# Sandwich kernel (landmark attention and a gated feed-forward), one core: the normalised x is made on ScalarE, and part two gets another order of stages

## The chip, the cores and the metric

One Trainium2 chip, of which the program uses one core. The metric is the device time in microseconds (us), the median of three executions. A separate execution is recorded by the profiler; its span is the time from its first to its last instruction.

## The reference, cut to what matters

```python
# x: (8, 2048, 256); 16 heads of 16; 64 landmarks (means of 32 tokens each)
x = x + layernorm(attn(layernorm(x), Wk, Wq, Wv, Wo, bo))
x = x + layernorm(ffn(layernorm(x), W_r, W_k, W_v, mu_r, mu_k))

def attn(x):                       # x is the normalised x
    k, q, v = heads(x @ Wk), heads(x @ Wq), heads(x @ Wv);  q = q / 4
    q_l, k_l = landmark_means(q), landmark_means(k)
    s1, s2, s3 = softmax(q k_l^T), softmax(q_l k_l^T), softmax(q_l k^T)
    out = s1 @ (pinv(s2, 6 iterations) @ (s3 @ v))
    return merge(out) @ Wo + bo

def ffn(x):                        # x_prev is x shifted by one token
    xr = mu_r * x + (1 - mu_r) * x_prev;  xk = mu_k * x + (1 - mu_k) * x_prev
    return sigmoid(xr @ W_r^T) * (square(relu(xk @ W_k^T)) @ W_v^T)

layernorm(x) = (x - mean) / sqrt(var + 1e-5)
```

## The kernel before

**Part one** (about the first 417 us) makes, for all eight batch elements, the landmarks, the softmax s2 and its pseudo-inverse. It also makes mean and variance of every token of x (`mv1`) and 1/std (`rstd1`), which stay in SBUF.

**Part two** makes everything else. It is cut into stages with short names; a stage belongs to a batch element b and, mostly, to a chunk c of 512 tokens (four chunks a batch element). The order of the stages is written out by hand in three lists: PRO (the start), BODY (repeated seven times, once for each batch element but the last), LAST. An entry ("N", 1, -1) is stage N of chunk 1 of the batch element before. Each engine (TensorE, VectorE, ScalarE, GpSimd, and SyncE with its DMA queue) runs through the same list and does its share of each stage, in that order and nothing else; semaphores make it wait for what the stage needs. So the list sets, on every in-order engine, what stands behind what. Stage X(c) loads a chunk of x, and these are the others:

| stage | TensorE, into which PSUM tiles | VectorE (V), ScalarE (S), GpSimd (G) |
|---|---|---|
| XA(c) | none | V: the normalised chunk, `xhat` |
| R | transposes of xhat, `bank` | S: xT high part, then V: low part |
| AQ, AK, AV | projections, `bank`, `acc`, `bank` | S: qh, kh, vv; V: ql, kl |
| B1, B2 | scores of landmarks and keys, `wide` | V: maxima, m3 |
| C1, C2 | scores of queries and landmark keys, `wide` | V: maxima, m1 |
| M | maxima turned, `bank` | V: m3m, then q_stack |
| FS(i), FV(i), i = 0..7 | scores `wide`, times v `acc` | S: exponentials e; V: sums uT |
| W, V | the landmark result | V: un; S: wbd |
| D | maxima turned, `bank` | S: m1T |
| E1, E2 | scores, `wide` | S: exponentials p |
| H | sums `bank` and products `acc` of p | S: logarithm and exponential of the sums, twice; V: oT |
| O | times Wo, `bank` | V: yy (with bias), its statistics |
| OA | none | S: the root; V: yy normalised; G: xm = yy + x |
| N, NA | none | N: V: statistics of xm. NA: S: the root; V: x2h |
| T, TA | transposes of x2h, `bank` | T: S: x2T; G: difference of neighbours. TA: V: xrT, xkT |
| GR, GB | times W_r, `bank` | S: the sigmoid sg, in two stages |
| GK, G2 | times W_k `acc`, times W_v `bank` | S: ka; V: ob |
| GS, GA | none | GS: V: statistics of ob. GA: S: the root; V: ob normalised; G: plus xm |

PSUM is the tight store: there are two `bank`, two `wide` and two `acc` tiles, and a stage uses both of its kind. TensorE can begin the next stage on a kind only when VectorE or ScalarE has drained the last one. "The root" of a normalisation is a pair of small ScalarE instructions (L351, L354) that first wait for the statistics from VectorE (L343); whatever stands behind them in ScalarE's order waits too. L335, L343 and L361 are lines of a helper class used by three normalisations, so the tile names tell them apart: norm_y (O, OA), norm_m (N, NA), norm_f (GS, GA).

Of the kernel before, what the change touches and what calls it, by code (L numbers as in the profile page):

```python
# [15 lines left out]
def sandwich(nc, x, Wk, Wq, Wv, Wo, bo, W_r, W_k, W_v, mu_r, mu_k, out):  # L16
# [23 lines left out]
    with ctx:  # L40
# [375 lines left out]
        PRO = [("R", 0), ("X", 2), ("X", 3), ("Q", 0), ("AK", 0), ("XA", 2),  # L416
# [3 lines left out]
        BODY = [("C1", 2, 0), ("R", 3, 0), ("GK", 1, -1), ("C2", 2, 0), ("O", 3, -1), ("B2", 2, 0), ("T", 2, -1),  # L420
# [1411 lines left out]
```

## Time and profile before

| | |
|---|---|
| median of three executions | 1852.48 us (1850.31 to 1857.23) |
| the profiled execution's own time | 1859.59 us |
| its span | 1857.9 us |
| TensorE busy (matmuls) | 1575.4 us, 85% |
| VectorE busy | 1370.3 us, 74% |
| ScalarE busy | 1041.2 us, 56% |
| GpSimd busy | 278.4 us, 15% |
| mean granted TensorE clock | 0.945 of full speed |

Part one ends at about 417 us. In part two stage M of the eight batch elements begins on VectorE at 487.5, 651.0, 821.4, 992.1, 1163.0, 1333.5, 1504.3 and 1680.3 us, so a batch element takes 170.5 to 171 us in the middle of the program. Busy shares are averages: what TensorE waits for between two matmuls decides.

### The profile page before, as it was taken

To read this page: it belongs to the slowest core of one execution; us is meant where nothing else is said; L and a number is where in the kernel's file an instruction comes from. 1 tells how busy PE (TensorE), PEld (TensorE's weight loads), DVE (VectorE), ACT (ScalarE), POOL (GpSimd) and SP (SyncE) were. 2 spreads that over 40 slices of the span, in tenths; PEclk is the share of its full clock that TensorE was granted. 3 is DMA by queue.
4 is the path that set the end of the run, shared out by engine and by line. 5 is a ranking of instruction groups with operands and counts; after the bars stand their busy time and mean duration, and the time that the engine had idled before them with its cause. 6 is when DMAs were issued, how large, how long until landed. Compare 5 with 4: busy or idle time off the path is not lost. (4 is left out here: it accounts for less than half of the span.)

```text
span 1857.9 us, 50685 instructions
## 1 busy us (share of the span) xinstructions
PE 1575.4 (85%) x21132; PEld 1087.1 (59%) x21132; DVE 1370.3 (74%) x3068; ACT 1041.2 (56%) x1663; POOL 278.4 (15%) x163
## 2 busy tenths in 40 slices
PE   4778888787689889899889998998989899988885
PEld 2768767773455564465456555644655565546453
DVE  6887777777558966895797579668947975795475
ACT  1689769972354465455545554654455455535452
POOL 5200020000001111121111111111211121110122
PEclk9789989998899999999999999999999999999898
DMA  8300100002211312131322122221213211221111
GB/s 272 97 5 4 60 22 29 3 26 67 72 41 42 73 54 56 50 80 34 92 54 58 50 58 69 58 55 50 73 41 92 54 51 55 61 58 33 36 35 35
DMA packets 125844, 104.66 MB, mean 56 GB/s; under 512 B 30513, under 2 KB 123569, under 8 KB 125617
## 3 DMA queue, kind: packets, MB, share of 16 engines
q1 hardware_dynamic: 125616, 101.42, 19.5%
q8 instruction: 169, 2.77, 0.6%
q14 instruction: 59, 0.48, 0.1%
HBM read 56.23 MB, written 19.92 MB: 41 GB/s over the span
## 5 line engine op out<-in xcount | busy, mean ns | idle before, releaser
L938 ACT ACTIVATE p<-wide 128x1024 f32<-128x1024 f32 x128 | 124.0, 1021 | 123.0 <-PE wide L1717 122.3
L1265 DVE TENSOR_REDUCE m<-wide 128x16 f16<-128x1024 f32 x128 | 150.6, 1218 | 39.9 <-PE wide L1601 39.6
L1777 PE MATMUL bank<-wrT,xrT 128*128 128x256 f32 x512 | 139.5, 433 | 43.8 <-ACT vv L904 35.9
L915 ACT ACTIVATE e<-wide 128x1024 f32<-128x1024 f32 x128 | 124.5, 1021 | 79.6 <-PE wide L1634 68.3
L1257 DVE TENSOR_REDUCE m<-wide 128x2 f32<-128x1024 f32 x128 | 150.0, 1215 | 2.9 <-PE wide L1581 2.9
L1777 PEld LDWEIGHTS bank<-wrT,xrT 128*128 128x128 f32 x512 | 109.4, 219 | 68.9 <-issue 39.8
L753 POOL TENSOR_TENSOR ob<-ob,xm 128x1024 f32<-128x1024 f32 x32 | 77.0, 2406 | 480.6 <-DVE ob L361 480.6
L1757 PE MATMUL bank<-wo,oT 128*128 128x256 f32 x512 | 120.9, 390 | 6.2 <-DVE xT L1225 3.6
L747 POOL TENSOR_TENSOR xkT<-x2T 128x1024 f32<-128x1024 f32 x32 | 60.7, 1897 | 430.5 <-ACT x2T L963 430.5
L1787 PE MATMUL acc<-xkT,wkT 128*128 128x512 f32 x256 | 118.8, 608 | 7.1 <-DVE xkT L1338 7.1
L737 POOL TENSOR_TENSOR xm<-yy,xres 128x1024 f32<-128x1024 f32 x32 | 78.2, 2443 | 307.0 <-DVE yy L361 163.9
L1799 PE MATMUL bank<-wvT,ka 128*128 128x256 f32 x512 | 119.3, 387 | 0.8 <-ACT x2T L963 0.4
L1757 PEld LDWEIGHTS bank<-wo,oT 128*128 128x128 f32 x512 | 96.4, 193 | 25.7 <-issue 8.3
L1799 PEld LDWEIGHTS bank<-wvT,ka 128*128 128x128 f32 x512 | 96.5, 192 | 16.2 <-issue 2.3
L1301 DVE TENSOR_TENSOR oT<-acc,oT 128x512 f32<-128x512 f32 x64 | 42.2, 682 | 81.3 <-ACT oT L949 81.1
L1653 PE MATMUL acc<-e,vv 128*17 128x64 f32 x4096 | 76.4, 222 | 25.5 <-ACT e L915 21.7
L971 ACT ACTIVATE sg<-bank 128x512 f32<-128x512 f32 x64 | 38.1, 597 | 104.4 <-PE bank L1777 84.9
L1543 PE MATMUL acc<-xT,w 128*128 128x512 f16 x384 | 92.1, 391 | 1.7 <-DVE xT L1225 1.7
L1543 PE MATMUL bank<-xT,w 128*128 128x512 f16 x384 | 89.4, 383 | 3.8 <-ACT x2T L963 1.9
L1565 PE MATMUL bank<-w,xT 128*128 128x256 f16 x768 | 89.2, 273 | 4.0 <-ACT x2T L963 2.8
L1653 PEld LDWEIGHTS acc<-e,vv 128*17 128x17 f32 x4096 | 61.1, 98 | 43.0 <-issue 25.8
L1565 PEld LDWEIGHTS bank<-w,xT 128*128 128x128 f16 x768 | 72.9, 98 | 21.0 <-issue 5.3
(284 smaller groups left out, 3796.9 us busy)
## 6 DMA issues: line engine op xcount, KB each, us to landing
x1in<-in_L_attn_x SPq DMA_DIRECT2D x8, 2048.0 KB, 8.3
xin<-in_L_attn_x SPq DMA_DIRECT2D x32, 512.0 KB, 4.2
k_stack<-kh SPq DMA_DIRECT2D x256, 64.0 KB, 2.0
xres<-in_L_attn_x SPq DMA_DIRECT2D x32, 512.0 KB, 4.1
out<-ob SPq DMA_DIRECT2D x32, 512.0 KB, 5.1
k_stack<-kl SPq DMA_DIRECT2D x128, 64.0 KB, 2.0
q_stack<-landmarks SPq DMA_DIRECT2D x192, 4.0 KB, 1.6
inverse<-X SPq DMA_DIRECT2D x8, 256.0 KB, 2.0
```

The costliest lines, as they stand in the source:

```text
L737: g.tensor_tensor(xm[c % 3][:, :, :], yy[:, :, :], xres[:, :, :], ALU.add).then_inc(xm_made, 1)
L915: sc.activation(e3[w][:, :], wide[w][:, :], ACT.Exp).then_inc(wide_drained[w], 1)
L938: sc.activation(p1[:, 2 * j:2 * j + 2, :], wide[w][:, :].rearrange("p (a n) -> p a n", a=2), ACT.Exp).then_inc(wide_drained[w], 1)
L1257: v.tensor_reduce(m3[:, 2 * j:2 * j + 2, c], wide[j % 2][:, :].rearrange("p (a n) -> p a n", a=2), AX.X, ALU.max).then_inc(wide_drained[j ...
L1265: v.tensor_reduce(m1[:, tiles, 2 * w:2 * w + 2, :].rearrange("p t q x -> p q t x"), wide[w][:, :].rearrange("p (q t x m) -> p q t x m", q= ...
L1543: ins = mm(dst[o][:, :], w16[:, w, wt, k, o * P:(o + 1) * P], xT[:, xt, k, :], start=(i == 0), stop=(i == len(TERMS) - 1))
L1565: ins = mm(bank[j][:, t * A:(t + 1) * A], xT[:, xt, k, tok], w16[:, 2, wt, k, :], start=(i == 0), stop=(i == len(TERMS) - 1))
L1653: ins = mm(acc[k][32 * q:32 * q + HS + 1, j * M:(j + 1) * M], vv[:, 2 * i + w, h, :], e3[w][:, h * M:(h + 1) * M], start=(w == 0 and j == ...
L1757: ins = mm(dst, oT[:, k, tok], wo[:, k, :], start=(k == 0), stop=(k == KB - 1))
L1777: ins = mm(bank[j][:, t * A:(t + 1) * A], xrT[:, k, tok], wrT[:, k, :], start=(k == 0), stop=(k == KB - 1))
L1787: ins = mm(acc[o][:, :], wkT[:, k, o * P:(o + 1) * P], xkT[:, k, :], start=(k == 0), stop=(k == KB - 1))
L1799: ins = mm(bank[j][:, t * A:(t + 1) * A], ka[:, k, tok], wvT[:, k, :], start=(k == 0), stop=(k == KB - 1))
```

## The change

VectorE no longer makes `xhat`. In part one it makes, once for each batch element, `shift1` = -mean/std (one instruction on 128x16). ScalarE then makes xhat = x * rstd1 + shift1, four instructions a chunk, one for each 128 tokens, with scale and bias read from SBUF for each token. The first two chunks are made on ScalarE at the end of its part one. And the lists PRO, BODY and LAST are written anew, for all engines: the same stages, another order. PRO shrinks from 30 entries to 12 and BODY begins at another point of the cycle.

```diff
+        shift1 = [sb(f"shift1{n}", [P, L // P]) for n in range(B)]
...
+        shift_made = sem("shift_made")
...
-        PRO = [("R", 0), ("X", 2), ("X", 3), ("Q", 0), ("AK", 0), ("XA", 2),
+        PRO = [("R", 0), ("AQ", 0), ("AK", 0), ("X", 2), ("Q", 0), ("K", 0),
...
+            def stage_XA(at, b, c):
+                if b or c >= 2:
+
+                    u = (at["R", c - 2] if c >= 2 else at["R", c + 2, 1]).bank
+                    for k in range(KB):
+                        act.wait_ge(bank_full[k], u + 1)
+                act.wait_ge(x_in[c % 2], 16 * (b * 2 + c // 2 + 1))
+                act.wait_ge(shift_made, B)
+                for t in range(NT):
+                    ins = sc.activation(xhat[c % 2][:, t, :], xin[c % 2][:, t, :], ACT.Identity,
+                                        bias=shift1[b][:, c * NT + t:c * NT + t + 1],
+                                        scale=rstd1[b][:, c * NT + t:c * NT + t + 1])
+                ins.then_inc(x_applied, 1)
...
+                v.scalar_tensor_tensor(out=shift1[n][:, :], in0=mv1[n][:, :, 0], scalar=-1.0, in1=rstd1[n][:, :],
+                                       op0=ALU.mult, op1=ALU.mult).then_inc(shift_made, 1)
...
-            def stage_XA(at, b, c):
-                if b or c >= 2:
-
-                    u = (at["R", c - 2] if c >= 2 else at["R", c + 2, 1]).bank
-                    for k in range(KB):
-                        dve.wait_ge(bank_full[k], u + 1)
-                dve.wait_ge(x_in[c % 2], 16 * (b * 2 + c // 2 + 1))
-                for t in range(NT):
-                    ins = v.tensor_scalar(xhat[c % 2][:, t, :], xin[c % 2][:, t, :], mv1[b][:, c * NT + t, 0:1],
-                                          rstd1[b][:, c * NT + t:c * NT + t + 1], ALU.subtract, ALU.mult)
-                ins.then_inc(x_applied, 1)
```

**Place A: behind stage O of chunk 1.** VectorE, before, from NA(0) behind O(1) on: x2h is NA(0), ql and kl are AQ(1) and AK(1) of the next batch element, the two m<-wide are B2(0) and B1(1), xrT and xkT are TA(0), yy is OA(1).

```order
L361 TENSOR_SCALAR x2h<-xm,norm_m_mv,norm_m_rstd 128x256 x4
L1232 SCALAR_TENSOR_TENSOR ql<-bank,qh 128x512 x2
L1257 TENSOR_REDUCE m<-wide 128x2 x2
L1238 SCALAR_TENSOR_TENSOR kl<-acc,kh 128x512 x2
L1338 SCALAR_TENSOR_TENSOR xrT<-xkT,mu,x2T 128x512 x2
L1338 SCALAR_TENSOR_TENSOR xkT<-xkT,mu,x2T 128x512 x2
L1344 COPY x2T<-x2T 128x2
L361 TENSOR_SCALAR yy<-yy,norm_y_mv,norm_y_rstd 128x256 x4
L1257 TENSOR_REDUCE m<-wide 128x2 x2
```

VectorE, with the change, the same place; m<-wide 128x2x2x4 is C2(0), norm_m is N(1):

```order
L362 TENSOR_SCALAR x2h<-xm,norm_m_mv,norm_m_rstd 128x256 x4
L1244 SCALAR_TENSOR_TENSOR ql<-bank,qh 128x512 x2
L1269 TENSOR_REDUCE m<-wide 128x2 x2
L1250 SCALAR_TENSOR_TENSOR kl<-acc,kh 128x512 x2
L1277 TENSOR_REDUCE m<-wide 128x2x2x4 x2
L362 TENSOR_SCALAR yy<-yy,norm_y_mv,norm_y_rstd 128x256 x4
L1350 SCALAR_TENSOR_TENSOR xrT<-xkT,mu,x2T 128x512 x2
L1350 SCALAR_TENSOR_TENSOR xkT<-xkT,mu,x2T 128x512 x2
L1356 COPY x2T<-x2T 128x2
L336 BN_STATS norm_m_st<-xm 128x6 x4
L344 BN_AGGR norm_m_mv<-norm_m_st 128x2 x4
L1269 TENSOR_REDUCE m<-wide 128x2 x2
```

Between O(1) and the maxima of B1(1), VectorE now has C2(0) and N(1) as well, and OA(1) stands directly ahead of TA(0). TensorE, with the change, behind O(1) and E2(2): AQ(1), B2(0), AK(1), T(0), D(3), C2(0), AV(1), B1(1); then come the 16 matmuls of H(2), R(2), and B2(1).

```order
L1555 MATMUL bank<-xT,w 128x512 x12
L1593 MATMUL wide<-kh,q_bd 128x512 x4
L1555 MATMUL acc<-xT,w 128x512 x12
L1778 MATMUL bank<-ident,x2h 128x128 x8
L1705 MATMUL bank<-ident,m 4x128 x16
L1613 MATMUL wide<-kA_bd,qh 128x128 x16
L1577 MATMUL bank<-w,xT 128x256 x24
L1593 MATMUL wide<-kh,q_bd 128x512 x4
```

Before, TensorE's next stage on `wide` behind B1(1) was C1(1), behind H(2) and D(3); now it is B2(1), behind H(2) and R(2).

**Place B: behind stage O of chunk 2.** ScalarE, before: the last of H(3), the roots of GA(0) and NA(2), then AV(2) (vv), which drains `bank` for GR(1) (sg):

```order
L947 ACTIVATE oT<-bank 128x512
L949 ACTIVATE oT<-oT 128x512
L351 ACTIVATE norm_f_ln<-norm_f_mv 128x4
L354 ACTIVATE norm_f_rstd<-norm_f_ln 128x4
L351 ACTIVATE norm_m_ln<-norm_m_mv 128x4
L354 ACTIVATE norm_m_rstd<-norm_m_ln 128x4
L904 ACTIVATE vv<-bank 128x32x16 x2
L971 ACTIVATE sg<-bank 128x512 x2
```

ScalarE, with the change: GR(1), the root of GA(0), XA(3), the root of NA(2), then H(3) (oT), which drains `bank` for R(3) (xT), and GK(1) (ka):

```order
L996 ACTIVATE sg<-bank 128x512 x2
L352 ACTIVATE norm_f_ln<-norm_f_mv 128x4
L355 ACTIVATE norm_f_rstd<-norm_f_ln 128x4
L888 ACTIVATE xhat<-xin,shift,rstd 128x256 x4
L352 ACTIVATE norm_m_ln<-norm_m_mv 128x4
L355 ACTIVATE norm_m_rstd<-norm_m_ln 128x4
L972 ACTIVATE oT<-bank 128x512
L974 ACTIVATE oT<-oT 128x512
L972 ACTIVATE oT<-bank 128x512
L974 ACTIVATE oT<-oT 128x512
L908 ACTIVATE xT<-bank 128x512 x2
L1006 ACTIVATE ka<-acc 128x512 x2
```

The root of NA(2), which waits for N(2) on VectorE, stood ahead of AV(2) and now stands ahead of H(3). The rest of the lists says, in the stages' names: with the change VectorE has AK(0), GS(3), C1(0), H(0), B1(0) in a row, while TensorE has AK(0), C1(0), H(0), B1(0); M is followed on TensorE directly by FS(0), where before C1(3) and G2(2) stood between; and T(3) stands behind GR(2), FV(1) and FS(2), with GA(1) directly ahead of NA(3) on VectorE.

## Rows read from the trace of the kernel before

**Rows 1.** The page: busy time of each engine, us and share of the span.
```profile
PE 1575.4 (85%) x21132; PEld 1087.1 (59%) x21132; DVE 1370.3 (74%) x3068; ACT 1041.2 (56%) x1663; POOL 278.4 (15%) x163
```

**Rows 2.** Stretches: length, busy PE, PEld, DVE, ACT, POOL; clock, DMA share, GB/s.
```profile
417.00:487.00 70.00, 50.08 (x352) 26.35 (x352) 51.17 (x64) 18.80 (x32) 3.06 (x6) 0.83 0.28 67
1163.00:1333.50 170.50, 153.98 (x1651) 97.82 (x1650) 129.44 (x285) 90.96 (x151) 26.59 (x12) 0.97 0.23 61
```

**Rows 3.** Groups of TensorE, 651 to 1504 us: busy, mean ns, idle before, releaser.
```profile
L1777 PE MATMUL bank<-wrT,xrT 128*128 128x256 f32 x320 | 86.1, 429 | 25.7 <-ACT vv L904 25.7
...
L1653 PE MATMUL acc<-e,vv 128*17 128x64 f32 x2560 | 46.7, 220 | 14.1 <-ACT e L915 10.9 <-issue 3.2
...
L1601 PE MATMUL wide<-kA_bd,qh 32*128 32x128 f16 x640 | 16.1, 216 | 6.8 <-DVE m L1257 6.8
```

**Rows 4.** Timeline of TensorE, 1072 to 1128 us: start, duration, engine, line.
```profile
1072.96 2.76 PE L1543 MATMUL bank<-xT,w 128*128 128x512 f16 x12
1075.66 0.40 PE L1581 MATMUL wide<-kh,q_bd 32*128 32x512 f16 x4
...
1078.58 1.04 PE L1766 MATMUL bank<-ident,x2h 128*128 128x128 f32 x8
...
1083.06 1.09 PE L1736 MATMUL bank<-p,ones_pair 128*32 128x512 f32 x8
...
1086.52 0.33 PE L1693 MATMUL bank<-ident,m 128*4 128x128 f16 x8
...
1089.10 0.41 PE L1601 MATMUL wide<-kA_bd,qh 32*128 32x128 f16 x16 [1.37 <-DVE m L1257]
...
1127.94 5.37 PE L1777 MATMUL bank<-wrT,xrT 128*128 128x256 f32 x16 [5.12 <-ACT vv L904]
```

**Rows 5.** Timeline of VectorE, 1072 to 1087 us.
```profile
1072.09 0.69 DVE L1309 TENSOR_TENSOR yy<-bank,bo_all 128x512 f32<-128x512 f32 x1 [0.96 <-PE bank L1757]
1072.87 1.41 DVE L335 BATCH_NORM_STATS2 norm_y_st<-yy 128x6 f32<-128x256 f32 x4
1074.45 0.38 DVE L343 BATCH_NORM_AGGREGATE norm_y_mv<-norm_y_st 128x2 f32<-128x6 f32 x4 [0.17 <-DVE norm_y_st L335]
1074.74 1.35 DVE L361 TENSOR_SCALAR x2h<-xm,norm_m_mv,norm_m_rstd 128x256 f32<-128x256 f32 x4
1076.01 1.29 DVE L1232 SCALAR_TENSOR_TENSOR ql<-bank,qh 128x512 f16<-128x512 f32 x2
1077.21 2.35 DVE L1257 TENSOR_REDUCE m<-wide 128x2 f32<-128x1024 f32 x2
1079.47 1.28 DVE L1238 SCALAR_TENSOR_TENSOR kl<-acc,kh 128x512 f16<-128x512 f32 x2
...
1083.80 1.41 DVE L1338 SCALAR_TENSOR_TENSOR xkT<-xkT,mu,x2T 128x512 f32<-128x512 f32 x2
...
1085.31 1.38 DVE L361 TENSOR_SCALAR yy<-yy,norm_y_mv,norm_y_rstd 128x256 f32<-128x256 f32 x4
```

**Rows 6.** Timeline of ScalarE at the long wait.
```profile
1118.41 0.63 ACT L949 ACTIVATE oT<-oT 128x512 f32<-128x512 f32 x1
...
1126.87 0.21 ACT L351 ACTIVATE norm_m_ln<-norm_m_mv 128x4 f32<-128x4 f32 x1 [4.23 <-DVE norm_m_mv L343]
```

**Rows 7.** Busy time in the long wait and just behind it.
```profile
1122.80:1127.80 5.00, 0.02 (x1) 0.00 (x0) 4.79 (x14) 0.90 (x4) 0.00 (x0) 1.00 0.08 11
1127.80:1131.20 3.40, 3.26 (x8) 2.66 (x9) 3.40 (x7) 0.48 (x1) 0.00 (x0) 0.52 0.07 11
```

**Rows 8.** Timelines of VectorE and GpSimd at 1131 us.
```profile
1131.41 3.42 DVE L361 TENSOR_SCALAR x2h<-xm,norm_m_mv,norm_m_rstd 128x256 f32<-128x256 f32 x4
...
1131.58 2.45 POOL L753 TENSOR_TENSOR ob<-ob,xm 128x1024 f32<-128x1024 f32 x1 [12.16 <-DVE ob L361]
```

**Rows 9.** Groups of VectorE and ScalarE over the whole program.
```profile
L1207 DVE TENSOR_SCALAR xhat<-xin,mv,rstd 128x256 f32<-128x256 f32 x128 | 58.5, 522 | 12.1 <-DMA xin<-in_L_attn_x 11.9 <-issue 0.2
...
L801 ACT ACTIVATE lm<-qlT 128x256 f16<-128x256 f32 x8 | 3.3, 418 | 0.2
```

More of the change, by code:

```diff
@@ L408, in sandwich @@
         fin_out = [sem(f"fin_out{i}") for i in range(2)]
-        PRO = [("R", 0), ("X", 2), ("X", 3), ("Q", 0), ("AK", 0), ("XA", 2),
[3 rows of a table removed]
-        BODY = [("C1", 2, 0), ("R", 3, 0), ("GK", 1, -1), ("C2", 2, 0), ("O", 3, -1), ("B2", 2, 0), ("T", 2, -1),
[19 rows of a table removed]
-        LAST = [("C1", 2, 0), ("R", 3, 0), ("GK", 1, -1), ("C2", 2, 0), ("GO", 0, -1), ("O", 3, -1), ("KC", 2, 0),
[18 rows of a table removed]
+        PRO = [("R", 0), ("AQ", 0), ("AK", 0), ("X", 2), ("Q", 0), ("K", 0),
+               ("AV", 0), ("C1", 0), ("R", 1), ("B1", 0), ("X", 3), ("XA", 2)]
+        BODY = [("KC", 0, 0), ("N", 0, -1), ("E1", 2, -1), ("O", 1, -1), ("NA", 0, -1), ("E2", 2, -1), ("AQ", 1, 0),
[19 rows of a table added]
+        LAST = [("N", 0, -1), ("E1", 2, -1), ("NA", 0, -1), ("O", 1, -1), ("E2", 2, -1), ("AQ", 1, 0), ("D", 3, -1),
[26 rows of a table added]
         USES = {"R": (1, 0, 0), "AQ": (1, 0, 0), "AK": (0, 0, 1), "AV": (1, 0, 0), "B1": (0, 1, 0), "B2": (0, 1, 0),
@@ L869, in _ @@
                 step[key[0]](*key[1:])
+            def stage_XA(at, b, c):
[10 more added lines that the diff above has]
+                ins.then_inc(x_applied, 1)
+            for c in range(2):
+                stage_XA(None, 0, c)
             act.wait_ge(p_pool, len(pool_steps))
@@ L998, in stage_GA @@
                 norm_f.root(act, n, c)
-            part2_program(act, {"GB": stage_GB, "R": stage_R, "AQ": stage_AQ, "AK": stage_AK, "AV": stage_AV, "V": stage_V,
+            part2_program(act, {"XA": stage_XA, "GB": stage_GB, "R": stage_R, "AQ": stage_AQ, "AK": stage_AK, "AV": stage_AV, "V": stage_V,
                                 "D": stage_D, "FS": stage_FS, "E1": lambda at, b, c: scores(at, c, 0),
@@ L1197, in _ @@
                 step[key[0]](*key[1:])
-            def stage_XA(at, b, c):
-                if b or c >= 2:
-                    u = (at["R", c - 2] if c >= 2 else at["R", c + 2, 1]).bank
-                    for k in range(KB):
-                        dve.wait_ge(bank_full[k], u + 1)
-                dve.wait_ge(x_in[c % 2], 16 * (b * 2 + c // 2 + 1))
-                for t in range(NT):
-                    ins = v.tensor_scalar(xhat[c % 2][:, t, :], xin[c % 2][:, t, :], mv1[b][:, c * NT + t, 0:1],
-                                          rstd1[b][:, c * NT + t:c * NT + t + 1], ALU.subtract, ALU.mult)
-                ins.then_inc(x_applied, 1)
-            for c in range(2):
-                stage_XA(None, 0, c)
             dve.wait_ge(p_pool, len(pool_steps))
@@ L1369, in _ @@
             v.memset(x2T[:, :, 0:1], 0.0).then_inc(carry, 1)
-            part2_program(dve, {"R": stage_R, "TA": stage_TA, "XA": stage_XA, "OA": stage_OA,
+            part2_program(dve, {"R": stage_R, "TA": stage_TA, "OA": stage_OA,
                                 "NA": stage_NA, "GA": stage_GA, "AQ": stage_AQ, "AK": stage_AK, "FV": stage_FV,
```

85 rows, old and new, of tables (BODY, LAST, PRO) are left out of this document.

## The prediction

> **What bounds the kernel now.** I read the page first: TensorE is busy 85% of the span, VectorE 74%, ScalarE 56% [rows 1]. Shares over the whole program hide the parts, so I then cut the trace into stretches, at stage M of each batch element. In a middle batch element of 170.5 us TensorE's matmuls cover 154.0, VectorE works 129.4, ScalarE 91.0, GpSimd 26.6 [rows 2]. So TensorE sets the pace, and only what ends one of its waits is worth time: 16.5 us in a batch element, and what the clock costs on top. VectorE is no bound on the average, but it is in places, since it serves its list in order.
>
> Third, I looked for those waits by groups of TensorE instructions over five batch elements. One place holds a third: the matmuls of GR waited 25.7 us, 5.1 in each. C1 and C2 waited 6.8, or 1.4, and FV waited 10.9, or 2.2, for exponentials [rows 3]. The timeline says where: 5.12 us ahead of GR(1), 1.37 ahead of C1(1) [rows 4]. The first wait is named for ScalarE's vv, stage AV(2), but the cause is further back. The root of NA(2) stands ahead of AV(2) in ScalarE's order, and it sat 4.23 us until VectorE had the statistics of N(2) [rows 6]. In those 5.0 us TensorE did nothing and VectorE worked 4.79 [rows 7]: VectorE was late there, and one of the stages that made it late is XA(3). The wait costs twice: in the 3.4 us behind it the granted clock was 0.52 [rows 7], half of 2.4 GHz, so that GR(1) took 5.37 us, about 1.7 more than the 3.7 that full clock would give.
>
> **The removed work.** xhat is 128 instructions of 522 ns on the mean, 58.5 us in all [rows 9]; in a batch element 16, or 8.4 us. A tensor_scalar of this shape, four in a row, takes 1.35 [rows 5], so a third of the 8.4 is something else. The rows show it on x2h, a stage of the same form: 3.42 us instead of 1.35, while GpSimd ran an addition of 2.45 [rows 8]. VectorE stands still for about what is left of such an addition. xhat no longer meets this.
>
> **The added work on ScalarE.** No row has a ScalarE instruction with scale and bias for each token. The nearest is lm, 128x256 from SBUF: 418 ns [rows 9]; four make 1.7 us. Bounds: not under 4 x 0.21 = 0.8 (an instruction with hardly any data [rows 6]), not over the 4 x 0.63 = 2.5 of twice the columns [rows 6]. I take 1.7, or 6.7 in a batch element, on an engine with 79.5 us free [rows 2]. What hides it is TensorE's work; where a ScalarE stage is waited for, it shows, and that is a rival below. By the Trainium skill, page "ScalarE: Activation LUTs", section "What ACT_TABLE_LOAD costs", such an instruction takes 186 ns plus 0.833 ns an element plus 93 ns for each pointer operand, and neighbours overlap by 93 ns; by it the stage would take about 2.1 us, an estimate, where the row gives 1.7. The same page, "Rules for kernel authors", says to use VectorE for multiplications and additions. That speaks against the move if ScalarE were the scarce engine; the rows say that it is not.
>
> The shift in part one is eight instructions on 128x16; statistics gathered four in 0.38 us [rows 5] give 0.1 each, a whole 128x512 addition 0.69 bounds it above [rows 5]: 0 to 5.5 us, and 1 of it likely, mostly under waits of VectorE. I take 0.
>
> **The new order, place A.** Count from TensorE's end of O(1). VectorE, from its second addition on: addition and statistics 2.65 us (1072.09 to 1074.74), NA(0) 1.27, AQ(1) 1.2, B2(0) 2.26, AK(1) 1.28 [rows 5]. Now come C2(0), of the same size as B, 2.3; OA(1) 1.3; TA(0), two pairs and a copy, 2.85; N(1) 1.87 (as 1072.87 to 1074.74); B1(1) 2.35. That is 19.3. OA(1) releases GpSimd's xm just as TA(0) starts; by rows 8 TA(0) then stands still for some 1.7. Sum 21.0. TensorE meanwhile: E2 0.9, AQ 2.7, B2 0.3, AK 2.6, T 1.0, D 1.2 with its wait, C2 0.35, AV 2.7, B1 0.35, H 3.5, R like T 1.0 [rows 4]: 16.6. B2(1) needs both wide tiles that B1(1) filled, so it ends at 21.2 instead of 17.0, a wait of 4.2. GK(0) behind it needs the acc tiles that VectorE's H(2) drains after B1(1): 0.4 more. Place A costs **4.6**; C1(1), the 1.4 of before, goes.
>
> **Place B.** Count from the end of O(2). VectorE: 2.65, GS(0) 1.87, OA(2) 1.3, B1(2) 2.3, GA(0) 1.3, N(2) 1.87 [rows 5], sum 11.3. Then ScalarE: the root 0.45, logarithm, exponential, logarithm of H(3) 1.9 [rows 6], and the second half of R(3) 0.5: 14.2. TensorE: AV 2.7, B1 0.35, GR 3.7, H 3.5, B2 0.35, R 1.0 [rows 4] = 11.6. The wait is **2.6**, and the 5.1 ahead of GR(1) is gone. XA(3), 1.7 on ScalarE, ends before N(2) and costs nothing. XA(3) on VectorE would have made it 1.35 to 3.4 longer.
>
> **Places C and D.** C: behind AK(0) VectorE has kl (1.3), GS(3) 1.87, C1(0) 2.3 [rows 5] = 5.5 until B1(0) finds wide free; TensorE has C1 0.35 and H 3.5 [rows 4]: **1.7**. D: FS(0) directly behind M waits for q_stack, an instruction of 0.7, about 0.8. T(3) waits for NA(3): VectorE behind M has q_stack 0.8, OA 1.3, GS 1.9, N 1.9, FV 0.6, GA 1.3, then NA(3) that stands still under GpSimd's addition, 3.3 [rows 5, 8]: 11.1, and 0.6 more since N(3) waits for xm. TensorE has 10.8 (FS 1, D 0.5, FV, FS, GR, FV, FS at 1.1, 1, 3.7, 1.1, 1, plus 1.4 of waits at FS(0) and FV(0)). T(3) waits 0.9 to 1.0. Together **1.8**. In the FS and FV row, D(0) and R(0) now stand between FS and FV where FV waited most; of the 2.2 [rows 3] I take off **1.0**.
>
> **The sum.** A batch element: -5.1 - 1.4 - 1.0 + 4.6 + 2.6 + 1.7 + 1.8 = +3.2 us. Two waits long enough for half clock were there before, and two (A, B) are there now: 0. From M of the first to M of the seventh are six such intervals: +19. The start, where VectorE works 51.2 of 70 us and TensorE 50.1 [rows 2], loses two XA and one C stage on VectorE: 2 x 1.35 + 2.3 = 5, so -5. LAST is another list, with the same kinds of waits; I put it at 0, plus or minus 10. Together +14. The profiled execution, 1859.6 us with a span of 1857.9, then has a span of 1872. It ran 7 over the median of 1852.5, so the median becomes **1867**, 0.8% slower.
>
> **Rivals.**
> - **The relief reaches TensorE (faster).** VectorE loses 8.4 us of 129.4. If places A, C and D do not wait, because VectorE gets there with work already done, the batch element loses the 5.1 and 1.4, 1.7 or more of half clock, 1.0 in FV, and keeps 2.6: -6.6, times six, -5: 1808. If half of A, C, D shows (4.1), -2.5 times six, -5: 1832. For it: the 5.1 is the largest wait and VectorE is its cause. Against: A counts from an event on TensorE, so VectorE cannot be ahead there. It decides when A, C and D together stay under 4.9 us (8.1 less the 3.2). Its middle is 1820, chance 0.33.
> - **Waits move, the sum stays.** The 10.7 of new waits absorb each other to about the 7.5 that go, since a stage behind a long wait finds the other engines ready: six times 0, less 5, and LAST's uncertainty: 1843 to 1861, chance 0.21.
> - **ScalarE is late.** XA(2) stands ahead of the exponentials of E2(1), and so ahead of H(1). At 2.5 us, all on the path, with XA(0) and XA(1) showing too: 3 to 5 us in each of seven batch elements on top of the forecast, 1888 to 1902. Against: 79.5 us free. Chance 0.07. The skill page's 2.1 us would make it 0.4 more a stage.
> - **The forecast**, 1862 to 1885 around 1867: 0.39.
>
> About 0.5% (9 us, 1843 to 1862) is what a measurement of this kernel can tell from no change. Faster is the first rival, 0.33; same the second, 0.21; slower the forecast and ScalarE, 0.46. The range for 8 in 10 reaches from inside the first rival, 1812, to the ScalarE case, 1892; the forecast's own is 1856 to 1883.
>
> **What would show it.** In the changed trace: xhat on ScalarE near 0.42 us each; VectorE busy about 8 us less a batch element; GR(1) without the long wait; new waits of TensorE at B2(1) (about 4, named for VectorE's m) and at R(3) (2 to 3, for ScalarE's oT), each with half clock behind; 1.7 at B1(0), 0.9 at T(3); batch elements of 174 instead of 170.6 us. If B2(1) waits under 2 us, the count of place A is wrong and the kernel is faster. If the tail from the last M on differs from 177.5 us by over 10, LAST decides, which I left at 0.

## The result, and the profile after

The changed kernel takes 1851.5 us in the median of 20 runs (1840.6 to 1856.9), the kernel before 1858.8 on the same chip (20 runs, 1848.2 to 1867.6). The ratio is 0.9955, interval 0.9938 to 0.9973: 0.45% faster. The forecast was 0.8% slower, 1.0078.

The page's row of busy times, to be held against [rows 1]:

```profile
PE 1575.8 (85%) x21132; PEld 1080.3 (58%) x21132; DVE 1340.7 (72%) x2948; ACT 1106.4 (60%) x1791; POOL 280.0 (15%) x163
```

VectorE lost 29.6 us, not the 58.5 of xhat, ScalarE gained 65.2, and TensorE has the same work. The span of the profiled execution fell from 1857.9 to 1853.5, 4.4 of the 7.2 us between the medians.

I cut both traces at stage M of each batch element. First stretches of the kernel before that are not in [rows 2] (length, busy PE, PEld, DVE, ACT, POOL, then the granted clock): start of part two, first batch element, and the last two stretches.

```profile
410.00:487.50 77.50, 52.73 (x429) 28.67 (x425) 58.10 (x78) 19.40 (x33) 3.06 (x6) 0.85 0.29 71
487.50:651.00 163.50, 141.99 (x1586) 89.53 (x1586) 116.00 (x242) 81.67 (x131) 17.62 (x8) 0.95 0.22 56
...
1504.30:1680.30 176.00, 158.03 (x1656) 100.39 (x1656) 132.94 (x288) 91.26 (x154) 26.59 (x12) 0.95 0.21 55
1680.30:1857.90 177.60, 135.32 (x1358) 89.96 (x1357) 96.79 (x252) 82.44 (x135) 38.57 (x16) 0.91 0.11 35
```

The same stretches of the changed kernel, and two of its middle ones:

```profile
410.00:480.80 70.80, 51.04 (x415) 27.86 (x410) 50.05 (x60) 30.81 (x57) 2.62 (x6) 0.88 0.34 85
480.80:645.70 164.90, 142.79 (x1570) 88.55 (x1570) 104.75 (x206) 86.56 (x141) 15.53 (x7) 0.92 0.21 55
...
819.60:993.60 174.00, 156.72 (x1652) 98.26 (x1650) 127.16 (x267) 99.21 (x166) 27.05 (x12) 0.95 0.22 58
...
1168.60:1339.40 170.80, 153.14 (x1652) 97.25 (x1650) 127.16 (x267) 99.30 (x166) 29.00 (x12) 0.97 0.23 60
...
1509.90:1676.40 166.50, 146.39 (x1636) 92.35 (x1634) 122.70 (x266) 94.41 (x158) 26.60 (x12) 1.00 0.20 52
1676.40:1853.50 177.10, 142.06 (x1410) 93.00 (x1410) 107.52 (x281) 87.21 (x144) 38.56 (x17) 0.95 0.12 37
```

A stretch is made up of TensorE's idle time and the time that its matmuls cover, so each change splits in two, in us. "Waits" is the idle time ahead of all of TensorE's instructions, summed over the trace; "matmuls" is the time that they cover (PE in the rows; the six middle stretches were taken one by one, and summed); "rest" is what the two leave over:

| stretch | length before, after | change | waits | matmuls | rest |
|---|---|---|---|---|---|
| start, to the first M | 77.5, 70.8 | -6.7 | -4.9 | -1.7 | -0.1 |
| first to seventh M | 1016.8, 1029.1 | +12.3 | +5.5 | +7.0 | -0.2 |
| seventh M to the end | 353.6, 343.6 | -10.0 | -4.8 | -4.9 | -0.3 |

The matmuls are the same in both kernels, but one stage GR (16 matmuls, 3.7 us) stands ahead of the seventh M in the old lists (368 of GR's matmuls between the first M and the seventh, 144 behind it) and behind it in the new ones (352 and 160). So like for like the matmuls of the middle took 10.7 us longer and those of the end some 9 us less: the granted clock fell from 0.96 to 0.95 in the middle and rose at the end. Length times what the clock lacks of 1.00 would give about 15 and 16 us for the two. That is too much, since part of the lower clock falls into waits, where no matmul runs: in the middle of the changed kernel 6.6 of its 51.2 us.

So the batch elements did get longer, by 2.1 us each. The end of the program, which I had put at 0, gave back nearly all of it, and there more by faster matmuls than by waits: the clock of 0.95 and 0.91 became 1.00 and 0.95.

The start holds a piece of part one. From the first matmul on xhat to the first M it is 70.6 us before and 65.3 after, 5.3 less; the other 1.4 stand ahead of it, where the work is all but the same. That first matmul comes between 406.4 and 419.1 us in the sixteen traces of this document, so a few us between two spans mean nothing by themselves.

Groups of TensorE over five batch elements, 645.7 to 1509.9 us, to be held against [rows 3]:

```profile
L1799 PE MATMUL acc<-xkT,wkT 128*128 128x512 f32 x162 | 84.6, 670 | 0.4
L1789 PE MATMUL bank<-wrT,xrT 128*128 128x256 f32 x320 | 73.9, 384 | 0.0
...
L1646 PE MATMUL wide<-q_stack,k_stack 97*128 97x128 f16 x640 | 45.2, 220 | 14.5 <-DVE m L1277 10.2 <-DVE q_stack L1291 4.3
...
L1665 PE MATMUL acc<-e,vv 128*17 128x64 f32 x2560 | 44.5, 220 | 5.4 <-ACT e L940 3.4 <-issue 2.0
...
L1548 PE MATMUL bank<-ident,xhat 128*128 128x128 f32 x160 | 26.1, 301 | 15.7 <-ACT oT L972 11.2 <-ACT m1T L956 3.7
L1778 PE MATMUL bank<-ident,x2h 128*128 128x128 f32 x160 | 22.8, 280 | 7.3 <-DVE x2h L362 6.0 <-ACT sg L996 1.3
L1593 PE MATMUL wide<-kh,q_bd 32*128 32x512 f16 x160 | 21.9, 411 | 26.6 <-DVE m L1269 20.9 <-DVE m L1277 5.6
```

GR waits for nothing now (25.7 before). The waits that came divide by five: B2(1) 20.9 / 5 = 4.2, B1(0) 5.6 / 5 = 1.1, R(3) 11.2 / 5 = 2.2, FS(0) 4.3 / 5 = 0.9, T(3) 6.0 / 5 = 1.2. The other 10.2 us of the FS row, 2.0 a batch element, are waits of FS for the maxima of C stages between them; before they were 0.4. GK's matmuls stand behind the wait of B2(1) and take 670 ns on the mean, where the kernel before had:

```profile
L1787 PE MATMUL acc<-xkT,wkT 128*128 128x512 f32 x160 | 72.4, 594 | 0.0
```

GR went the other way, from 429 to 384 ns.

### The profile page after: what moved, and what is told of

The parts are those of the page before. It is cut to its first block and busy times, and to the rows that moved or that the text cites. A ratio compares the mean times of both kernels' runs of the same rounds, so it can differ in the third digit from the quotient of the medians.

```text
span 1853.5 us, 50725 instructions
## 1 busy us (share of the span) xinstructions
PE 1575.8 (85%) x21132; PEld 1080.3 (58%) x21132; DVE 1340.7 (72%) x2948; ACT 1106.4 (60%) x1791; POOL 280.0 (15%) x163
## 3 DMA queue, kind: packets, MB, share of 16 engines
q8 instruction: 169, 2.77, 0.6%
## 5 line engine op out<-in xcount | busy, mean ns | idle before, releaser
L940 ACT ACTIVATE e<-wide 128x1024 f32<-128x1024 f32 x128 | 124.5, 1020 | 71.4 <-PE wide L1646 70.6
L1799 PE MATMUL acc<-xkT,wkT 128*128 128x512 f32 x256 | 134.4, 674 | 7.4 <-DVE xkT L1350 7.0
L1789 PE MATMUL bank<-wrT,xrT 128*128 128x256 f32 x512 | 118.2, 384 | 1.6 <-DVE xrT L1350 1.6
L1789 PEld LDWEIGHTS bank<-wrT,xrT 128*128 128x128 f32 x512 | 94.9, 190 | 20.3 <-issue 4.9
L1555 PE MATMUL bank<-xT,w 128*128 128x512 f16 x384 | 98.9, 412 | 5.4 <-DVE xT L1237 4.7
L1244 DVE SCALAR_TENSOR_TENSOR ql<-bank,qh 128x512 f16<-128x512 f32 x64 | 43.3, 687 | 81.8 <-ACT qh L914 81.7
L1006 ACT ACTIVATE ka<-acc 128x512 f32<-128x512 f32 x64 | 38.1, 596 | 107.6 <-PE acc L1799 107.3
L1577 PE MATMUL bank<-w,xT 128*128 128x256 f16 x768 | 94.0, 282 | 3.9 <-ACT m1T L956 3.6
L1799 PEld LDWEIGHTS acc<-xkT,wkT 128*128 128x128 f32 x256 | 53.3, 219 | 69.9 <-issue 61.2
L1646 PE MATMUL wide<-q_stack,k_stack 97*128 97x128 f16 x1024 | 73.0, 221 | 21.2 <-DVE m L1277 14.2
L1321 DVE TENSOR_TENSOR yy<-bank,bo_all 128x512 f32<-128x512 f32 x64 | 43.7, 686 | 64.5 <-PE bank L1769 64.5
```

The lines of the kernel that those rows point to most:

```text
L940: sc.activation(e3[w][:, :], wide[w][:, :], ACT.Exp).then_inc(wide_drained[w], 1)
L1555: ins = mm(dst[o][:, :], w16[:, w, wt, k, o * P:(o + 1) * P], xT[:, xt, k, :], start=(i == 0), stop=(i == len(TERMS) - 1))
L1577: ins = mm(bank[j][:, t * A:(t + 1) * A], xT[:, xt, k, tok], w16[:, 2, wt, k, :], start=(i == 0), stop=(i == len(TERMS) - 1))
L1789: ins = mm(bank[j][:, t * A:(t + 1) * A], xrT[:, k, tok], wrT[:, k, :], start=(k == 0), stop=(k == KB - 1))
L1799: ins = mm(acc[o][:, :], wkT[:, k, o * P:(o + 1) * P], xkT[:, k, :], start=(k == 0), stop=(k == KB - 1))
```

## Places A and B in the changed trace

TensorE at place A and B of one batch element:

```profile
1102.48 0.61 PE L1593 MATMUL wide<-kh,q_bd 32*128 32x512 f16 x2 [3.75 <-DVE m L1269]
1103.53 0.61 PE L1593 MATMUL wide<-kh,q_bd 32*128 32x512 f16 x2 [0.43 <-DVE m L1269]
1104.21 5.32 PE L1799 MATMUL acc<-xkT,wkT 128*128 128x512 f32 x8
...
1141.77 2.18 PE L1548 MATMUL bank<-ident,xhat 128*128 128x128 f32 x8 [2.03 <-ACT oT L972]
```

VectorE ahead of it, and GpSimd's addition at the same time:

```profile
1093.01 1.37 DVE L362 TENSOR_SCALAR yy<-yy,norm_y_mv,norm_y_rstd 128x256 f32<-128x256 f32 x4
1094.30 3.54 DVE L1350 SCALAR_TENSOR_TENSOR xrT<-xkT,mu,x2T 128x512 f32<-128x512 f32 x2
1097.76 1.40 DVE L1350 SCALAR_TENSOR_TENSOR xkT<-xkT,mu,x2T 128x512 f32<-128x512 f32 x2
1099.19 0.17 DVE L1356 COPY x2T<-x2T 128x2 f32<-128x2 f32 x1
1099.27 1.40 DVE L336 BATCH_NORM_STATS2 norm_m_st<-xm 128x6 f32<-128x256 f32 x4
...
1101.15 2.32 DVE L1269 TENSOR_REDUCE m<-wide 128x2 f32<-128x1024 f32 x2
```

```profile
1094.51 2.77 POOL L745 TENSOR_TENSOR xm<-yy,xres 128x1024 f32<-128x1024 f32 x1 [2.44 <-issue]
```

OA(1) ends, GpSimd starts xm, and TA(0)'s first pair takes 3.54 us where the second takes 1.40; statistics and then B1(1) follow in order, and B2(1) sits until the first maximum of B1(1) is done. This is the row of events that the forecast counted.

The group rows say where VectorE's relief went:

```profile
L888 ACT ACTIVATE xhat<-xin,shift,rstd 128x256 f32<-128x256 f32 x128 | 66.0, 590 | 0.0
...
L1350 DVE SCALAR_TENSOR_TENSOR xrT<-xkT,mu,x2T 128x512 f32<-128x512 f32 x64 | 59.8, 976 | 10.6 <-POOL xkT L755 10.6
L362 DVE TENSOR_SCALAR yy<-yy,norm_y_mv,norm_y_rstd 128x256 f32<-128x256 f32 x128 | 59.2, 525 | 3.0 <-ACT norm_y_rstd L355 2.9
```

In the kernel before, xrT had 50.3 us (828 ns) and yy 45.1 (417 ns). They grew by 9.5 and 14.1 us: the standing still beside GpSimd did not go away with xhat, other stages now meet it.

## The experiments

Each ratio is to the kernel before on the same chip, with its interval. Unless said, a kernel is the changed one with the edit shown.

### 1. The order alone, and the engine alone

The first kernel is the kernel before (xhat on VectorE) with the new lists, the second the changed kernel with the old lists.

```diff
 e1: PRO, BODY, LAST of the change; XA stays in VectorE's code
 e2: PRO, BODY, LAST of before;     XA in ScalarE's code
```

> The three new lists, with xhat still made on VectorE as before the change. Theory 1 (TensorE's waits decide, and VectorE's share of XA matters only where a waited stage stands behind it): the new lists put XA(0) and XA(1) on VectorE between C1(2) and B2(3), ahead of M, where the changed kernel has no wait, and XA(3) behind N(2), where it costs nothing at R(3). So M waits 1 to 3 us in each batch element, the waits at B2(1) (4.2) and R(3) (2.3) stay, and the kernel is 0.5 to 1.5% slower than the one before the change. Rival (VectorE's total load decides): VectorE's xhat is 58.5 us in all, so the kernel is slower than the changed one by most of that, 2.5 to 3.5% over the one before.

> The three lists of before, with xhat made on ScalarE. Theory 1: the wait of 5.1 us ahead of GR(1) has XA(3) (3.4 us on VectorE) in its cause, so it falls to 1.7 to 3.7 us and the other waits stay: 1.5 to 3.5 us in each of six or seven batch elements and some half clock, ratio 0.983 to 0.993. Then the new lists take back what the move gave. Rival (the lists bring the gain, the move brings nothing because ScalarE is late with 2.1 us a stage in the old lists): ratio 0.998 or over, and the wait ahead of GR(1) stays over 4 us or new waits for ScalarE's exponentials appear.

Measured: e1 1883.5 us, 1.0156 (1.0122 to 1.0189), just over theory 1's 1.5% and far from the rival's 2.5. e2 1865.3 us, 1.0078 (1.0047 to 1.0110), as its rival had it. Each half alone makes the kernel slower, together they make it faster. In the new lists the engine is worth 1.0156 to 0.9955, 2.0%; in the old ones it costs 0.8%. In e1 B2(1) waits the same 4.2 us as in the changed kernel, so that wait is not VectorE's share of xhat. What xhat costs on VectorE there is new waits at B1(3) 1.0 and M 0.6, and 0.3 more at R(3).

Why e2 lost shows in ScalarE's timeline:

```profile
1026.12 2.06 ACT L882 ACTIVATE xhat<-xin,shift,rstd 128x256 f32<-128x256 f32 x4
1028.75 2.08 ACT L882 ACTIVATE xhat<-xin,shift,rstd 128x256 f32<-128x256 f32 x4 [0.57 <-DMA xin<-in_L_attn_x]
1030.73 1.91 ACT L934 ACTIVATE e<-wide 128x1024 f32<-128x1024 f32 x2
```

and in TensorE's, which needs those exponentials:

```profile
1032.78 0.62 PE L1720 MATMUL wide<-m1T,neg_sel 4*128 4x512 f16 x4 [3.40 <-ACT e L934]
```

XA(1) and XA(2) stand ahead of the exponentials of FS(7). GR(1) gained what was expected (5.1 to 2.4), and E1(0) took 3.4 in its place. Theory 1 for e2 had left this out; the rival had named it.

### 2. The old lists with XA(2) in a better place

```diff
 BODY of e2:  ("XA", 1, 1),
-("XA", 2, 1), ("FS", 7, 0), ("G2", 3, -1), ... ("H", 0, 0),
+("FS", 7, 0), ("G2", 3, -1), ... ("H", 0, 0), ("XA", 2, 1),
```

> The lists of before with xhat on ScalarE, and one entry of BODY moved: XA(2) behind H(0), away from the exponentials of FS(7). Theory (in the old lists the move costs a new wait of 3.5 us at E1(0), because XA(2) on ScalarE waits for the load of x with the exponentials queued behind it): that wait falls under 1, the 2.7 us won ahead of GR(1) stay, and the ratio is 0.990 to 0.998. Rival (XA(1), 2.4 us of ScalarE in the same place, is enough): the wait at E1(0) stays over 2 us, ratio 1.00 to 1.01.

Measured: 1847.5 us, 0.9946 (0.9918 to 0.9974). One moved entry turns +0.8% into -0.5%, what the three new lists reach. E1(0) waits 0.75 instead of 3.4. So this was the cause of e2's loss.

### 3. Place A: one stage moved, then the whole place

```diff
 e3: ("TA", 0, -1), -("N", 1, -1), ("B1", 1, 0), +("N", 1, -1), ("H", 2, -1)
 e5: ("C2", 0, 0), ("AV", 1, 0), ("TA", 0, -1), ("B1", 1, 0), ("H", 2, -1), ("OA", 1, -1),
     ("R", 2, 0), ("B2", 1, 0), ("GK", 0, -1), ("N", 1, -1), ("X", 0, 1), ("AQ", 2, 0), ("NA", 1, -1)
```

> The changed kernel with one entry moved: N(1) stands behind B1(1) instead of ahead of it. Theory 1 (TensorE's wait at B2(1) is VectorE's row up to B1(1)): the wait falls from 4.2 by N(1)'s 1.9 to about 2.3 us, 1.9 in each of six batch elements, and less half clock behind it: 11 to 20 us against the changed kernel, ratio to the one before 0.985 to 0.990. Rival (the wait goes on to NA(1) and GK(0), where N(1) is now late): sum of waits unchanged, ratio 0.995 as the changed kernel.

> The changed kernel with four stages of place A moved in BODY: TA(0) ahead of OA(1), so that GpSimd's addition no longer runs beside TA(0); B1(1) directly behind TA(0); N(1) and NA(1) behind B2(1) and GK(0). Theory 1 (VectorE's row up to B1(1) makes TensorE's wait at B2(1)): 4.2 us at B2(1) fall under 1, nothing of it comes back at GK(0), six times 3.5 to 4.5 us and half clock behind it, 21 to 35 us: ratio to the one before 0.976 to 0.985. Rival (VectorE is simply full between O(1) and T(1), so the wait goes to E1(3), GR(0) or T(1)): the sum of TensorE's waits stays within 1 us of the changed kernel's 17.0 in a batch element, ratio 0.993 to 0.997.

Measured: e3 1840.9 us, 0.9934 (0.9906 to 0.9963), nearer to its rival. B2(1) fell to 2.4 us but GK(0) now waits 1.9, for oT of H(2) on VectorE, and all waits of a batch element stay at 17.2: its group rows (650 to 1460 us, as for e5 below) show the wait going from one to the other.

```profile
L1780 PE MATMUL acc<-xkT,wkT 128*128 128x512 f32 x144 | 77.0, 684 | 9.6 <-DVE oT L1294 9.6
...
L1574 PE MATMUL wide<-kh,q_bd 32*128 32x512 f16 x144 | 19.5, 403 | 17.6 <-DVE m L1250 12.0 <-DVE m L1258 5.6
```

e5 puts both OA(1) and N(1) behind B1(1) and H(2): 1807.9 us, 0.9732 (0.9690 to 0.9774), more than theory 1 had. The same group has no long wait left, and GK runs at 608 ns:

```profile
L1780 PE MATMUL acc<-xkT,wkT 128*128 128x512 f32 x156 | 72.7, 608 | 0.0
...
L1574 PE MATMUL wide<-kh,q_bd 32*128 32x512 f16 x160 | 17.8, 384 | 5.6 <-DVE m L1258 5.6
```

All waits fell from 17.2 to 13.8 us a batch element. The gain of 2.2% over the changed kernel is 41 us. Between the first M and the seventh the profiled execution is 44.3 us shorter (984.8 for 1029.1): 21.6 are waits, 22.8 are faster matmuls (898.2 us for 921.0) at a clock of 0.98 instead of 0.95. So mending the wait gave as much again through the clock.

### 4. Is it GpSimd's addition? TA(0) ahead of OA(1)

```diff
-("OA", 1, -1), ("AV", 1, 0), ("TA", 0, -1),
+("TA", 0, -1), ("OA", 1, -1), ("AV", 1, 0),
```

> The changed kernel with TA(0) ahead of OA(1) in place A and nothing else, so that TA's first two-input addition no longer starts as GpSimd gets xm. Theory 1 (VectorE stands still for what is left of GpSimd's addition, 3.54 us for xrT instead of 1.4): xrT takes 1.4, N(1) has to wait for xm instead, and about 1 to 2 us of the 4.2 at B2(1) goes, ratio to the changed kernel 0.990 to 0.996 (to the kernel before 0.985 to 0.992). Rival (N(1) waits out the same addition): B2(1) keeps 3.8 to 4.4 us, ratio to the kernel before 0.993 to 0.998.

Measured: 1840.9 us, 0.9904 (0.9871 to 0.9936). VectorE's timeline:

```profile
1078.11 1.41 DVE L1331 SCALAR_TENSOR_TENSOR xrT<-xkT,mu,x2T 128x512 f32<-128x512 f32 x2
...
1080.95 1.38 DVE L362 TENSOR_SCALAR yy<-yy,norm_y_mv,norm_y_rstd 128x256 f32<-128x256 f32 x4
1084.85 1.41 DVE L336 BATCH_NORM_STATS2 norm_m_st<-xm 128x6 f32<-128x256 f32 x4 [2.52 <-POOL xm L726]
```

The standing still is gone, 1.41 instead of 3.54 us, so its cause is shown. The time is not saved: the statistics wait 2.52 us for the same addition, and B2(1) waits 4.7 where it was 4.2. On the wait the rival was right in kind, and even too low. The ratio lies in theory 1's range, but not for its reason: all waits are 17.6 a batch element, 17.2 in the changed kernel. Its five middle stretches are 170.3 to 171.1 us long at a clock of 0.97 to 0.98, where three of the changed kernel's are 174 to 175 at 0.94 and 0.95.

### 5. Place B, alone and with A

```diff
 e4, e6: ("N", 2, -1), ("XA", 3, 0), ("XR", 3, -1), -("NA", 2, -1), ("H", 3, -1), +("NA", 2, -1)
 e6 has the edit of e5 too
```

> The changed kernel with one entry moved: NA(2) behind H(3) instead of ahead of it, so that ScalarE drains H(3) before it waits for the statistics of N(2). Theory 1: the wait of 2.3 us at R(3) falls under 0.5, 2 us in each of six batch elements and half clock behind it: 11 to 20 us against the changed kernel, ratio to the one before 0.985 to 0.990. Rival (VectorE's H(3) or NA(2) is late next, so GK(1) or T(2) wait instead): ratio 0.995.

> Both mends: place A as in the run before this one, and NA(2) behind H(3). If the waits are independent, the gains add: ratio 0.974 to 0.983, the sum of TensorE's waits near 11.5 us in a batch element. If one only covers the other, the ratio is that of the better single one.

Measured: e4 1839.5 us, 0.9927 (0.9897 to 0.9957): the wait of R(3), 2.3 us, is gone, 0.8 comes back at C2(1) and GK(1). e6 **1804.4 us, 0.9717** (0.9677 to 0.9756), 2.8% under the kernel before and 2.4% under the changed one. Its waits are 12.5 us a batch element where e5 has 13.8, so the two mends add; its time is the lowest here, but its six runs (1797.7 to 1811.6) do not tell it from e5's (1799.9 to 1811.0).

### 6. xhat back on VectorE in the mended lists

```diff
 e11: the lists of e6, XA in VectorE's code as before
```

> The lists with places A and B mended (0.9717 of the kernel before with xhat on ScalarE), but xhat on VectorE as before. Theory 1 (with the lists of the change the engine was worth 1.0156 to 0.9955, or 2.0%, because VectorE was late at A and B; with the two mended VectorE is still late at M and behind it): 1.0 to 2.5% over the kernel with xhat on ScalarE, that is 0.982 to 0.997 of the kernel before. Rival (the order is all of it, and the engine matters little once A and B are mended): 0.970 to 0.978.

Measured: 1825.4 us, 0.9832 (0.9796 to 0.9868). ScalarE's xhat is worth 1.2% there, as theory 1 had it. xhat on VectorE in these lists:

```profile
L1194 DVE TENSOR_SCALAR xhat<-xin,mv,rstd 128x256 f32<-128x256 f32 x128 | 46.0, 422 | 0.2 <-issue 0.2
```

422 ns instead of 522 [rows 9], while yy keeps 526: in the mended lists xhat itself no longer meets GpSimd, and the 12 us that I counted as part of the relief belong to the order and not to the engine.

### 7. LAST in the old order

```diff
 LAST: the same stages, sorted by the order in which the kernel before issues them
```

> The changed kernel with PRO and BODY as they are, but the stages of LAST in the order in which the lists of before have them. Theory (the new LAST is what brought the 10 us from the seventh M on): the time rises by 7 to 13 us over the changed kernel, ratio to the one before 0.999 to 1.003. Rival (xhat on ScalarE brought it, whatever the order): ratio 0.994 to 0.997.

Measured: 1866.8 us, 1.0035 (1.0002 to 1.0069). Its two last stretches:

```profile
1507.10:1684.40 177.30, 157.36 (x1690) 101.61 (x1689) 137.53 (x293) 98.45 (x167) 29.08 (x13) 0.98 0.20 50
1684.40:1864.30 179.90, 137.14 (x1358) 90.95 (x1357) 96.88 (x252) 82.31 (x135) 36.56 (x16) 0.89 0.11 35
```

357.2 us from the seventh M to the end, 343.6 in the changed kernel, and a clock of 0.89 in the tail instead of 0.95. Behind the same BODY the order of LAST is worth 13.6 us and turns slower than before into faster: 7.5 us in waits, the rest in slower matmuls. The waits are those of the tail, 32.1 us against 24.5, and most of that is GR, which waits for xrT from VectorE. GR in the tail of this kernel, and of the changed one:

```profile
L1763 PE MATMUL bank<-wrT,xrT 128*128 128x256 f32 x80 | 24.6, 476 | 10.0 <-DVE xrT L1324 10.0
...
L1789 PE MATMUL bank<-wrT,xrT 128*128 128x256 f32 x96 | 22.1, 383 | 1.6 <-DVE xrT L1350 1.6
```

The kernel before has 7.9 us of that wait in its tail. The other traces agree: from the seventh M on, every kernel with the new BODY and the new LAST takes 343.6 to 350.1 us, every one with the old LAST 349.7 to 358.6.

### 8. The new LAST behind the old BODY

```diff
 e13: kernel before,             LAST sorted by the order of the change
 e14: kernel of experiment 2,    LAST sorted by the order of the change
```

> The kernel before, xhat on VectorE and PRO and BODY as they were; only what is left of the program behind the last pass of BODY is issued in the order that the changed kernel gives it. Theory 1 (the gain that the prediction put at 0 is the order of LAST: with the changed kernel's other lists it was worth 0.9955 against 1.0035, or 0.8%, the 5.1 us wait of GR(1) in the row of the seventh batch element goes and less half clock stands in the tail): from M of the seventh batch element to the end 340 to 347 us instead of 353.6, ratio 0.990 to 0.996. Rival (the tail is shorter only when ScalarE makes xhat, or only behind the new BODY): 350 to 357 us and a ratio of 0.998 to 1.003.

> xhat on ScalarE with PRO and BODY of the kernel before, XA(2) behind H(0), which with the old LAST gave 0.9946, and LAST in the changed kernel's order. Theory 1 (engine and LAST add up): 0.983 to 0.990, under the changed kernel's 0.9955, so that the changed BODY and not LAST is what holds the changed kernel back. Rival: 0.992 to 0.998.

Measured: e13 1855.4 us, 0.9978 (0.9951 to 1.0004). e14 1844.8 us, 0.9934 (0.9914 to 0.9954), no better than 0.9946 without it. The last stretches of e13:

```profile
1506.60:1677.80 171.20, 148.53 (x1603) 94.42 (x1602) 120.61 (x260) 86.40 (x145) 24.23 (x11) 0.95 0.21 55
1677.80:1855.60 177.80, 142.35 (x1410) 93.37 (x1410) 107.43 (x281) 87.22 (x144) 38.57 (x17) 0.94 0.11 37
```

349.0 us instead of 353.6: 4.6 us, not 13.6. The tail has the changed kernel's waits (24.6 us, 31.3 with the old list), but the stretch ahead of it, with 22.6 us of waits instead of 18.0, pays for the seam between old BODY and new LAST:

```profile
1662.98 0.62 PE L1563 MATMUL wide<-kh,q_bd 32*128 32x512 f16 x4 [4.33 <-DVE kl L1220]
```

and GR(1)'s 5.1 us stand there too, since the old BODY still issues that place in its last pass. The 349.0 lies between the two theories, the ratio at the rival's edge. In e14 the tail's waits fall as well (24.5 us, 31.7 in the kernel of experiment 2), the stretch ahead of it takes all of it back (26.9 us of waits for 18.1), and the end takes 350.0 us for 349.7. So theory 1 is wrong in its strong form: the shorter waits of the tail come with the list alone, but at this seam they are paid back in part or whole, and neither kernel's time differs clearly from that of the same kernel with the old LAST.

### 9. The wait ahead of GR(1), with the old lists

```diff
 e9, in the kernel before; e12, in the kernel of experiment 2:
+("AV", 2, 1), ("GA", 0, 0), ("NA", 2, 0), ("S", 0, 1), -("AV", 2, 1), ("GR", 1, 0)
```

> The kernel before, xhat on VectorE, with one entry of BODY moved: AV(2) stands ahead of GA(0) and NA(2), so that the root of NA(2) is no longer ahead of the copy vv in ScalarE's order. Theory 1 (the 5.1 us wait of GR(1) is a matter of that order): the wait of GR(1) falls under 1 us in each batch element, the 1.7 us of half clock behind it goes too, and the ratio to the kernel before is 0.96 to 0.985. Rival (the wait goes on to the next thing that VectorE is late for, as in the run in which N(1) was moved behind B1(1)): GR(1) is free but H(3), B2(2) or R(3) waits for most of 5 us instead, the sum of listed waits stays at 15 to 17 us, and the ratio is 0.99 to 1.00.

> The lists of the kernel before with xhat on ScalarE and two entries of BODY moved: XA(2) behind H(0), which alone gave 0.9946, and AV(2) ahead of GA(0) and NA(2). Theory 1: GR(1), which still waited 2.4 us there, is free, its half clock goes, D(1) keeps 2.2: 0.975 to 0.987. Rival (the wait goes on to B2(2) or R(3)): 0.990 to 0.996.

Measured: e9 1847.7 us, 0.9947 (0.9916 to 0.9977). GR(1) waits 0.6 instead of 5.1, so the root of NA(2) ahead of vv was the cause. But C1(2) behind it now waits 3.3, for the maxima of B1(2), as its group row over five batch elements shows (C1(1)'s 1.4 and C1(2)'s 3.3):

```profile
L1582 PE MATMUL wide<-kA_bd,qh 32*128 32x128 f16 x640 | 17.0, 224 | 25.2 <-DVE m L1238 23.1 <-DVE m L1246 2.1
```

All waits fell by 1.8 a batch element (16.2 to 14.4). Of the 5.1 that I had called a gain to be had, two thirds only moved: the waits end a little under the rival's 15 to 17, and the ratio is the rival's. e12 gave 1.000 (0.9977 to 1.0023): waits of 16.6 instead of 15.8, no gain at all, against both expectations. Its new waits are at C1(2) 1.4 and C2(2) 2.0. Two of its stretches take 173 us, at a clock of 0.96, and three take 168, at 0.98 and 0.99; why the clock differs stays open.

## Why the prediction was wrong

- **What bounds the kernel** was right: TensorE's waits, place by place. VectorE's average said little.
- **The four places** were nearly right. Forecast and measured, us a batch element: A 4.6, 4.2; B 2.6, 2.3; C 1.7, 1.1; D 1.8, 2.1 (FS(0) 0.9 and T(3) 1.2); GR(1) and C1(1) gone, as said; FV 1.0 off, measured 1.5 (10.9 to 3.4 over five, for exponentials). With the measured numbers the listed terms sum to +1.7 instead of +3.2.
- **Waits that I did not list** went too: D(1) 1.1, E1(3) 1.0 and FS for exponentials 0.7 of the kernel before are not in the new one; FS for maxima (0.4 to 2.0), R(1) 0.7 and others came. All waits rose by 0.9 a batch element (5.5 over six).
- **The clock, put at 0**, cost 10.7 / 6 = 1.8 us a batch element in slower matmuls. "Two waits long enough for half clock were there before, and two (A, B) are there now" does not fix the size. The stage GR that moved behind the seventh M took off 3.7 / 6 = 0.6. So 0.9 + 1.8 - 0.6 makes the +12.3 for the six against +19, and that this came near is partly luck: the sum of waits was put too high by 2.3 a batch element, and the clock, left out, filled most of that gap.
- **The start** was right: -5 forecast, -6.7 measured, and -5.3 without the piece of part one.
- **LAST, "another list, with the same kinds of waits; I put it at 0, plus or minus 10"** is the step that failed. The end measured -10.0, the edge of that allowance, and it alone turned a forecast of slower into faster: -6.7 + 12.3 is +5.6, 0.3% slower. The new LAST does not have the same waits: behind the last M they are 24.5 us instead of 31.3, mostly because GR waits 1.6 us there instead of 7.9 (GK's waits rose from 4.6 to 7.0). And between the seventh M and the eighth, where the old order still has GR(1)'s wait of 5.1 and the new one repeats neither the 4.2 of place A nor the 2.3 of place B, the granted clock is 1.00 instead of 0.95. Experiment 7 shows that the order of LAST makes the gain, experiment 8 that most of it needs the new BODY ahead of it. The forecast's own test looked at too short a piece: the tail from the last M on changed by 0.5 us only (177.6 to 177.1), since in the new order more work stands in it (1410 matmuls for 1358), and 9.5 of the 10.0 us show between the seventh M and the eighth.
- **The result lies in the range of the second rival**, "waits move, the sum stays" (1843 to 1861). It had the waits nearly right (0 for +0.9), but it left out the clock in the loop and had LAST at 0 too, and the two cancelled: right by luck.
- **ScalarE's price** was too low: 590 ns measured, 418 taken; a stage of four takes 2.06 us, not 1.7. It cost nothing, since no engine waited for xhat. By the Trainium skill, page "ScalarE: Activation LUTs", section "What ACT_TABLE_LOAD costs", scale and shift as pointer operands make 585 ns an instruction, an estimate that the trace bears out; my row lm has no such operands. That ScalarE's place in the order can matter is shown by e2.
- **VectorE's relief** was 129.4 - 127.2 = 2.2 us a batch element where I wrote 8.4 less. I had counted the standing still in xhat as removed; it went to yy and xrT. The Trainium skill, page "SBUF — State Buffer", section "SBUF: two separate sides", has it that a VectorE instruction with two SBUF inputs and a GpSimd one that reads SBUF hold the shared port pair in turn; xrT's 3.54 us beside xm's 2.77, and 1.41 with TA(0) ahead of OA(1), agree.
- **The price of the two halves** was not in the forecast. The order alone costs 1.6%; with that order, ScalarE's xhat is worth 2.0%.

**Open**: what the new LAST would give behind the old BODY with a better seam, and why equal waits get a different clock (below).

## What to carry to other kernels

Where an order is written for a start, a loop and an end, forecast each of the three by itself, place by place: here the loop lost 12 us and the end won 10. When a wait is removed from an in-order list, look for what the engine is late for next before counting the gain: for waits of 5.1, 4.2 and 2.3 us, moving one entry lowered the sum of TensorE's waits by 1.8, 0 and 1.1, and only moving both stages that stood ahead of the late one (e5) lowered it by 3.4 of the 4.2. Moving work to an idle engine pays or costs by its place in that engine's order: the same move was +0.8%, and -0.5% with one entry moved.

## What the runs showed of the hardware that I had not expected

- Equal waits do not get an equal clock. In the changed kernel the stretches from 819.6 and from 1168.6 us have the same work and 17.3 and 17.7 us of waits, but granted clocks of 0.95 and 0.97, and are 174.0 and 170.8 us long. Small edits move this too: the stretches of e10 hold more waits, 17.6 us, and are 3 us shorter than three of the changed kernel's. So half a per cent of this kernel or more hangs on it.
- An instruction that stands still beside a GpSimd addition lasts about until that ends: 3.54 us for a pair beside an addition of 2.77. When it is moved away (e10), the addition takes 2.35, and the engine waits 2.52 for its result instead.
